# Another order of the parts in the step that runs six transformer layers

## What was changed

Only the order changes, and with it the shifts of some parts and the lists that say who follows whom in a bank. On TensorE the first products of the feed-forward (hidden 0, 1, 2) all run at shift 3, ahead of scores of tile 0, which moves from shift 2 to shift 1. The two halves of the output projection are apart: tile 1 closes a step at shift 2, tile 0 comes two parts later at shift 3. V's projections stand on either side of the turn and the variance behind the mean. The three other engines' lists follow, and w1 of the next layer is fetched a step earlier, after the copies of V.

```diff
--- before.py
+++ after.py
@@ -237,10 +237,10 @@
 
 
         PJ = [("sin_k1", 1), ("vev0", 1), ("vev1", 1), ("sin_q0", 0), ("sin_q1", 0), ("sin_k0", 0)]
-        TB = [("ev_k1", 2), ("evP0", 2), ("evP1", 2), ("ev_q0", 1), ("ev_q1", 1), ("ev_k0", 1)]
-        SB = [("msk0", 2), ("msk1", 2), ("evO0", 2), ("evO1", 2)]
-        F6 = [("res", 3), ("add2", 4), ("gat1", 3)]
-        F7 = [("gat0", 4), ("gat2", 4), ("cen", 3), ("fsd", 3), ("norm", 3)]
+        TB = [("evP0", 2), ("evP1", 2), ("ev_q0", 1), ("ev_q1", 1), ("ev_k0", 1), ("ev_k1", 1)]
+        SB = [("msk1", 2), ("evO0", 2), ("evO1", 2), ("msk0", 1)]
+        F6 = [("add2", 4), ("gat1", 3), ("res", 2)]
+        F7 = [("cen", 3), ("fsd", 3), ("norm", 3), ("gat0", 3), ("gat2", 3)]
 
         def vacated(pe, u, banks, own):
 
@@ -453,11 +453,11 @@
 
                 reload(st, 0, next_part, "q")
                 reload(st, 0, next_part, "k")
-                reload(st, 3, next_w1)
                 reload(st, 2, next_wo)
                 reload(st, 3, next_w2)
                 reload(st, 0, next_part, "v")
                 run(values, 1)
+                reload(st, 2, next_w1)
                 ahead(st, 3, next_fv)
                 ahead(st, 3, next_tab)
 
@@ -749,7 +749,7 @@
             def hidden(u, j):
 
                 pe.wait_ge(S["aff"], u.n + 1)
-                if j == 1 and u.b == 0:
+                if j == 0 and u.b == 0:
                     pe.wait_ge(S["w1_in"], 16 * u.layer + 16)
                 vacated(pe, u, (F7, F6, F7)[j], f"gat{j}")
                 m = FFP[j]
@@ -777,31 +777,31 @@
                     if u is not None:
                         part(u, *args)
 
-                run(scores, 2, 0)
-                run(hidden, 4, 0)
-                run(turn, 2, "k1")
+                run(scores, 2, 1)
                 run(project, 1, "k1")
-                run(hidden, 4, 2)
-                run(scores, 2, 1)
-                run(out_proj, 3, 0, True)
-                run(out_proj, 3, 1, False)
+                run(out_proj, 3, 0, False)
+                run(down, 4)
+                run(mean, 3)
                 run(project, 1, "v0")
-                run(down, 4)
+                run(turn_p, 2, 0)
+                run(variance, 3)
                 run(project, 1, "v1")
-                run(mean, 3)
-                run(turn_p, 2, 0)
+                run(spread, 3)
+                run(turn_p, 2, 1)
                 run(project, 0, "q0")
-                run(turn_p, 2, 1)
+                run(turn, 1, "q0")
+                run(hidden, 3, 0)
                 run(attend, 2, 0)
-                run(turn, 1, "q0")
-                run(variance, 3)
+                run(turn, 1, "q1")
                 run(project, 0, "q1")
-                run(spread, 3)
-                run(turn, 1, "q1")
                 run(attend, 2, 1)
                 run(turn, 1, "k0")
+                run(hidden, 3, 2)
+                run(hidden, 3, 1)
+                run(scores, 1, 0)
                 run(project, 0, "k0")
-                run(hidden, 3, 1)
+                run(turn, 1, "k1")
+                run(out_proj, 2, 1, True)
 
             pe.wait_ge(S["pads"], 68)
             for l in range(LAYERS):
@@ -1123,38 +1123,38 @@
                     if u is not None:
                         part(u, *args)
 
-                run(cosine, 1, "k0")
                 run(sine, 1, "k0")
-                run(mask_add, 2, 0)
-                run(gate, 4, 0)
-                run(row_max, 2, 0)
-                run(gate, 4, 1)
+                run(mask_add, 2, 1)
+                run(row_max, 2, 1)
+                run(row_sum, 2, 0)
+                run(residual, 3)
                 run(cosine, 1, "k1")
-                run(mask_add, 2, 1)
+                run(row_inv, 2, 0)
                 run(sine, 1, "k1")
-                run(row_max, 2, 1)
-                run(gate, 4, 2)
-                run(residual, 3)
-                run(row_sum, 2, 0)
-                run(row_inv, 2, 0)
+                run(norm_max, 1, "q")
+                run(centre, 3)
+                run(row_sum, 2, 1)
                 run(add_down, 4)
-                run(row_sum, 2, 1)
                 run(row_inv, 2, 1)
-                run(centre, 3)
                 run(norm_inv, 1, "q")
+                run(rstd, 3)
                 run(norm2, 1, "k0")
+                run(normal, 3)
                 run(norm2, 1, "k1")
                 run(norm_max, 1, "k")
                 run(cosine, 0, "q0")
                 run(sine, 0, "q0")
                 run(norm_inv, 1, "k")
                 run(norm2, 0, "q0")
-                run(rstd, 3)
-                run(normal, 3)
+                run(gate, 3, 0)
                 run(cosine, 0, "q1")
                 run(sine, 0, "q1")
                 run(norm2, 0, "q1")
-                run(norm_max, 0, "q")
+                run(gate, 3, 1)
+                run(mask_add, 1, 0)
+                run(gate, 3, 2)
+                run(row_max, 1, 0)
+                run(cosine, 0, "k0")
 
             dve.wait_ge(S["pads"], 68)
             for l in range(LAYERS):
@@ -1360,7 +1360,7 @@
 
                 act.wait_ge(S["cen"], u.n + 1)
                 if u.earlier(1):
-                    act.wait_ge(S["hid2"], u.n)
+                    act.wait_ge(S["hid1"], u.n)
                 nc.scalar.activation(fq, fc, ACT.Square).then_inc(S["fsq"], 1)
 
             def f_sqrt(u):
@@ -1408,34 +1408,34 @@
 
                 run(x_shift, 0)
                 reload(st, 0, "q")
-                run(gelu, 4, 1)
-                run(gelu, 4, 0)
-                run(turned, 2, "k1")
+                run(x_high, 0)
+                run(exps, 2, 0)
                 run(square, 1, "k1")
-                run(x_high, 0)
-                run(gelu, 4, 2)
+                run(f_shift, 3)
+                run(exps, 2, 1)
                 run(norm_sqrt, 1, "q")
-                run(exps, 2, 0)
+                run(f_square, 3)
                 reload(st, 0, "k")
                 run(v_out, 1, 0)
-                run(exps, 2, 1)
-                run(f_shift, 3)
+                run(f_sqrt, 3)
+                run(p_out, 2, 0)
                 run(v_out, 1, 1)
-                run(f_square, 3)
-                run(p_out, 2, 0)
+                run(p_out, 2, 1)
+                run(affine, 3)
                 run(square, 0, "q0")
-                run(p_out, 2, 1)
+                run(turned, 1, "q0")
+                run(norm_sqrt, 1, "k")
+                run(gelu, 3, 0)
+                run(o_out, 2, 0)
                 reload(st, 0, "v")
-                run(norm_sqrt, 1, "k")
-                run(o_out, 2, 0)
-                run(turned, 1, "q0")
-                run(f_sqrt, 3)
+                run(turned, 1, "q1")
                 run(square, 0, "q1")
-                run(turned, 1, "q1")
-                run(affine, 3)
                 run(o_out, 2, 1)
                 run(turned, 1, "k0")
+                run(gelu, 3, 2)
+                run(gelu, 3, 1)
                 run(square, 0, "k0")
+                run(turned, 1, "k1")
 
             for l in range(LAYERS):
                 for b in range(BATCH):
@@ -1532,20 +1532,20 @@
 
                 reload(st, 0, split_part, "q", w_next)
                 run(add, 1, "k0")
-                run(less_max, 2, 0)
+                run(less_max, 2, 1)
+                run(p_norm, 2, 0)
                 run(x_low, 0)
-                run(less_max, 2, 1)
+                run(p_norm, 2, 1)
                 reload(st, 0, split_part, "k", w_next)
-                run(p_norm, 2, 0)
-                run(p_norm, 2, 1)
                 run(scale, 1, "q0")
                 run(scale, 1, "q1")
                 run(add, 1, "k1")
+                run(scale, 1, "k0")
                 reload(st, 0, split_part, "v", w_next)
-                run(scale, 1, "k0")
+                run(scale, 1, "k1")
                 run(add, 0, "q0")
-                run(scale, 1, "k1")
                 run(add, 0, "q1")
+                run(less_max, 1, 0)
 
             for l in range(LAYERS):
                 for b in range(BATCH):
```

## What the kernel has to compute

```python
def attn_layer(x, Wqkv, qs, ksc, Wo):
    qkv = x @ Wqkv
    q, k, v = jnp.split(qkv, 3, -1)          # 16 heads of 64
...
    q = l2norm(q) * qs
    k = l2norm(k) * ksc
    q = q * cos * scale + rotate_half(q) * sin * scale
    k = k * cos * inv + rotate_half(k) * sin * inv
    out = local_attention(q, k, v)           # windows of 32, each looks at 64 keys
    return out @ Wo

def ffn_layer(x, g, bln, W1, b1, W2, b2):
    mu = x.mean(-1, keepdims=True)
    var = ((x - mu) ** 2).mean(-1, keepdims=True)
    xn = (x - mu) / jnp.sqrt(var + 1e-05) * g + bln
    a, gate = jnp.split(xn @ W1 + b1, 2, -1)
    return a * jax.nn.gelu(gate, approximate=False) @ W2 + b2

for i in range(6):
    x = attn_layer(shift_tokens(x), Wqkv[i], q_scale[i], k_scale[i], Wo[i]) + x
    x = ffn_layer(shift_tokens(x), ln_g[i], ln_b[i], W1[i], b1[i], W2[i], b2[i]) + x
```

## The kernel as it stood

| what | value |
|---|---|
| time, median of three | 2141.07 us (2140.65 to 2147.79) |
| the profiled execution's own time | 2138.37 us |
| its span | 2136.3 us |
| TensorE busy | 1831.9 us, 86% |
| VectorE busy | 1533.2 us, 72% |
| ScalarE busy | 1489.7 us, 70% |
| GpSimd busy | 1368.6 us, 64% |
| chain that ended last | PE 74%, issue 10%, ACT 6%, DVE 6%, POOL 2% |

### Profiler output for the unedited kernel

The page is one execution under the profiler, slowest core; times in us unless marked ns, Lnnn a source line. Parts: engine busy times, 40 slices in busy tenths (PEclk is TensorE's granted clock), DMA queues, the critical chain, the costliest instruction groups (busy, mean ns, idle before and its releaser), DMA issues.

```text
span 2136.3 us, 77002 instructions
## 1 busy us (share of the span) xinstructions
PE 1831.9 (86%) x33532; PEld 1522.3 (71%) x33532; DVE 1533.2 (72%) x2331; ACT 1489.7 (70%) x1895; POOL 1368.6 (64%) x681
## 2 busy tenths in 40 slices
PE   6688874799888989899898889888989898898987
PEld 5455553677777777777777778777878777777775
DVE  3688854777677767777777777776777777687762
ACT  2799963577676767767676767777767677677763
POOL 1355424676777676777667776767776677667661
PEclk8899996899999989999999999998999999899997
DMA  3000001131323231323223232314132222323130
GB/s 113 35 1 1 2 1 42 41 80 43 82 59 86 55 75 41 92 53 78 63 53 73 59 86 55 76 40 105 40 92 49 62 73 65 70 53 73 42 86 9
DMA packets 70572, 123.06 MB, mean 58 GB/s; under 512 B 15902, under 2 KB 17950, under 8 KB 69854
## 3 DMA queue, kind: packets, MB, share of 16 engines
q1 hardware_dynamic: 70238, 118.14, 22.8%
HBM read 21.09 MB, written 2.62 MB: 11 GB/s over the span
## 4 chain that ended last, share of the span: by engine, by line
PE 74%; issue 10%; ACT 6%; DVE 6%; POOL 2%; DMA 0%; DVEq 0%; SPq 0%; ACTq 0%; POOLq 0%
PE ps L669 10%; PE ps L709 9%; PE ps L722 8%; PE ps L657 8%; PE ps L661 7%; PE ps L658 7%; PE ps L683 6%; PE ps L759 6%; PE ps L693 4%; DVE arena L1020 3%; PE ps L771 3%; PE ps L745 2%; PE ps L730 1%; ACT arena L1192 1%; ACT arena L1199 1%
## 5 line engine op out<-in xcount | busy, mean ns | idle before, releaser
L1495 POOL TENSOR_TENSOR arena<-arena 128x1024 f32<-128x1024 f32 x192 | 455.6, 2373 | 179.6 <-DVE arena L1020 179.6
L1008 DVE TENSOR_TENSOR arena<-ps,tab 128x1024 f32<-128x1024 f32 x192 | 235.0, 1224 | 261.3 <-PE ps L669 194.8
L1502 POOL TENSOR_TENSOR arena<-arena 128x1024 f32<-128x1024 f32 x192 | 363.6, 1904 | 83.8 <-DVE arena L1045 83.8
L657 PE MATMUL ps<-w_hi,x_hi 128*128 128x512 f32 x576 | 271.5, 471 | 131.5 <-DVE arena L1020 120.2
L1300 ACT ACTIVATE arena<-ps 128x1024 f32<-128x1024 f32 x192 | 196.6, 1024 | 242.7 <-PE ps L661 242.7
L1508 POOL TENSOR_TENSOR arena<-arena 128x1024 f32<-128x1024 f32 x96 | 182.8, 1904 | 180.1 <-DVE arena L1059 180.1
L1326 ACT ACTIVATE arena<-ps 128x1024 f32<-128x1024 f32 x192 | 196.7, 1025 | 75.7 <-PE ps L669 75.7
L658 PE MATMUL ps<-w_lo,x_hi 128*128 128x512 f32 x576 | 243.9, 423 | 0.0
L669 PE MATMUL ps<-consts,arena 128*128 128x128 f32 x1536 | 232.1, 300 | 5.9 <-issue 4.7
L657 PEld LDWEIGHTS ps<-w_hi,x_hi 128*128 128x128 f32 x576 | 116.1, 202 | 165.6 <-DVE arena L1020 98.8
L1020 DVE TENSOR_TENSOR arena<-ps,tab 128x1024 f32<-128x1024 f32 x192 | 233.0, 1214 | 0.0
(11 more groups left out here) (133 smaller groups left out, 3680.4 us busy)
## 6 DMA issues: line engine op xcount, KB each, us to landing
arena<-arena SPq DMA_DIRECT2D x672, 128.0 KB, 2.4
arena<-arena SPq DMA_DIRECT2D x96, 64.0 KB, 2.4
arena<-w_qk SPq DMA_DIRECT2D x10, 512.0 KB, 3.8
arena<-w_att SPq DMA_DIRECT2D x6, 512.0 KB, 3.6
wo<-w_att SPq DMA_DIRECT2D x24, 128.0 KB, 3.0
w<-w_ffn SPq DMA_DIRECT2D x6, 341.0 KB, 3.8
tables<-arena SPq DMA_DIRECT2D x1, 1536.0 KB, 5.1
tab<-tables SPq DMA_DIRECT2D x6, 256.0 KB, 2.9
```

Source lines behind the costliest of these rows:

```text
L657: pe.matmul(p_ps[:, 512 * c:512 * c + 512], hi, w_hi[:, w], start=True, stop=False)
L1008: nc.vector.tensor_tensor(rotated[f].rearrange("p (h d) -> p h d", d=DH), p_ps.rearrange("p (h d) -> p h d", d=DH), rep(tab[u.layer % 2][: ...
L1495: nc.gpsimd.tensor_tensor(rotated[f], rotated[f], sines[int(f[1])], ALU.add).then_inc(S["add_" + f], 1)
L1502: nc.gpsimd.tensor_tensor(r, r, rep(ninv[f], 2, DH), ALU.mult).then_inc(S["scl_" + f], 1)
```

## On the chip

Run time went down by 4.2%.

The changed kernel took 2053.73 us (median of four, 2040.52 to 2058.2) against 2141.04 us, a ratio of 0.9575 with an interval of 0.9526 to 0.9623: 4.25% faster. The time lies under the predicted range. The profiled execution took 2040.52 us, its span is 2038.7 us; the one before took 2138.37 us with a span of 2136.3 us.

What follows compares the result with a forecast made beforehand. TensorE's waiting was taken to set the 36.4 us step: 2.15 us removed, 2.1 us of new waits, so -2 to -5 us over 48 steps, and -6 us in the drain, giving 2130 us, range 2075 to 2190.

Steps and rivals of the forecast that it cites:

- q1's wait: TensorE, q1's projection behind q0's: the wait for VectorE to read the single projection buffer, 2.15 us a step, should go.
- The new waits: TensorE in each step: waits the new order brings, 2.1 us back for the 2.15 us removed.
- the down product behind the residual: TensorE, behind the second output half: 4.1 us and 0.3 us to start, against 3.4 us of work, 1.0 us waiting.
- v0 behind the sine of k1: TensorE, V's first projection: cosine, reciprocal and sine, 2.7 us, against down and mean with 2.1 us, 0.6 us waiting.
- two shorter ones: TensorE: v1 waiting for v0's copy, and the turn of the second probabilities, together 0.5 us.
- The drain: End of the kernel: the last unit's feed-forward ends earlier, -6 us.
- issue: TensorE, within the many small products of scores and attention: 10% of the chain, left as it is.
- The table load: ScalarE: one table load fewer, claimed to be off the path.

## Afterwards

### Why the prediction was wrong

The prediction said 2130 us, 2075 to 2190, little changed. The kernel took 2053.73 us, ratio 0.9575 (0.9526 to 0.9623).

**The main cause of the gain.** In the kernel before, the cosine of q0 writes a buffer that the turn of q0 of the unit before reads. That turn stood behind the first half of attention, so VectorE sat idle, cosine and sine came late, and q1's projection waited 2.16 us in every step of 36.6 us. The change has the turn directly behind q0's projection. Moving that turn ahead of attention in the old order, and with it only the small products of the variance and the copies on ScalarE that belong there, took the time to 2040.9 us (ratio 0.9541, 0.9516 to 0.9567), all that the whole change gave. Giving q0 two buffers in the old order and moving nothing took it to 1997.27 us (0.9357, 0.9302 to 0.9412). Putting the turn back behind attention in the new order, and q1's turn behind q1's projection, took it to 2203.22 us, 3.1% slower than the kernel before. The gain has two parts of about the same size: TensorE waits less, and with the long pause gone its clock falls less often, so that the same work takes less time.

**That q1's wait would go was right; the reason given was not.** The prediction said that q1's projection waited 2.15 us because it stood close behind q0's and shared the projection buffer, and that the change puts attention and a turn between them. Both stood between them already. The wait of TensorE named the sine; one step further back, VectorE's row for the cosine named a turn on TensorE: 2.38 us of idle time "<-PE ps L669" near 1233 us. That row was not followed. It leads to the wait for a buffer; the run with two buffers shows that no other order was needed.

**The new waits: right in kind, too large.** Forecast were waits of the down product behind the residual (1.0 us), v0 behind the sine of k1 (0.6 us) and two shorter ones (0.5 us), 2.1 us a step together, which just ate the 2.15 us. Measured were 0.75, 0.32 and 0.13 us, 1.2 us together. For the down product the chain mask, maximum, sum, residual had been summed to 4.1 us and 0.3 us to start; it took 3.9 us, began 0.1 us after the projection beside it, and the down product followed 0.15 us after its end. V0's wait had been summed from a cosine, a reciprocal and a sine, 2.7 us, behind the start of the down product; the sine ended 2.2 us after that start (1207.41 to 1209.63 us). Of the two shorter waits, v1's came in 4 of 35 steps, and the turn of the second probabilities hardly waited (0.7 us in 35 steps for its input). TensorE's idle time thus fell by 0.95 us a step, from 3.9 to 2.9 us, where a fall of 0.05 us was forecast. Over 48 steps that is an estimated 46 us.

**The step that failed most: the work itself was taken to cost the same.** The prediction summed waits alone. TensorE's busy time a step fell from 32.7 to 31.4 us with equal products, and the granted clock between 700 and 1900 us rose from 0.93 to 0.99 of 2.4 GHz. Over the whole profiled execution TensorE's busy time fell by 52.0 us (1831.9 to 1779.9), of the 97.6 us by which the span became shorter. The four small products that spread the norm's scale, which stand right behind q1's projection and so close behind the pause, show it. In the kernel before, from 700 to 1900 us:

```profile
L745 PE MATMUL ps<-consts,arena 128*128 128x128 f32 x132 | 32.3, 394 | 0.0
```

In the changed kernel, where they no longer follow that pause:

```profile
L745 PE MATMUL ps<-consts,arena 128*128 128x128 f32 x136 | 21.1, 278 | 0.0
```

And in the old order with four idle products in the pause, where they stand as before:

```profile
L745 PE MATMUL ps<-consts,arena 128*128 128x128 f32 x136 | 20.8, 276 | 0.0
```

In the old order the granted clock fell to its lower level, 1.2 GHz, 29 times between 700 and 1900 us, that is in 32.8 steps, for 157 us together; 24 of these falls began in the 2.2 us pause before q1's projection or within 1.4 us of its end. In the new order it fell 7 times in 35.0 steps, for 27 us together. The Trainium skill, page "TensorE: Matmul & The Clock Gate", section "HAM oscillation — how this bites in real kernels", says of a matmul kernel that each wait for data throttled TensorE again, so that the work behind it started cold. The trace agrees in kind: 24 of 29 falls at the pause, and 394 against 278 ns. How much of the time is the clock's was measured by filling the pause of the old order with four products that nobody reads: 2093.33 us against 2138.58 for the kernel before beside it, ratio 0.9806 (0.9757 to 0.9855), at a granted clock of 0.98. As an estimate that is a lower bound, since the idle products took 2.3 us a step and removed only 1.7 us of idle time (3.9 to 2.2 us). By the busy time the clock's part of the change is an estimated 52 of 98 us, about half, if all of the shorter busy time is the clock's; the rest, 46 us, is idle time. In the new order with the turn put back, the same filling gave 20 us (2203.22 to 2182.83), so the clock's share depends on the order; how it depends stays open.

**The drain gave almost nothing.** The forecast was 6 us for the last unit's earlier end. From the last projection's last products to the end the profiled execution took 73.0 us before and 71.8 us after, 1.1 us less. From the first projection to the last it took 1735.3 us before and 1639.1 us after, 96.2 us less, so the gain lies in the steps.

**The loss named "issue" was left as it was, and it stayed.** TensorE's pauses in which it waits for nothing that the profile shows took 1.6 us a step before (51.8 us over 32.8 steps) and after (57.4 us over 35.0 steps).

**The table load was put off the path, and no run speaks against it.** ScalarE loads one table fewer a step in the changed kernel. The kernel before with the turn of q0 ahead of attention loads four tables a step and the changed kernel three, and the first is not slower: 2040.9 against 2053.73 us. No run changed the loads alone.

### What to carry to other kernels

When an engine waits in every step, follow the wait back through the other engines until a row names work of the waiting engine itself: here TensorE waited for VectorE, which waited for a part that TensorE had later in its own list. Such a loop is opened by moving that one part ahead (4.6%) or, where there is room, by a second buffer (6.4%), before the whole order is changed. The Trainium skill, page "Perfetto Trace Analysis", section "Optimization Strategy", says that the same gap repeating can mean that there is too little memory for the next tile; here one more buffer of 128x1024 took the repeating gap of 2.16 us to 0.0.

### What the runs showed of the hardware

- With a pause of 2.2 us in every step TensorE's clock fell to 1.2 GHz 29 times in 32.8 steps, 24 times in that pause or within 1.4 us of its end: the granted clock was 0.93 with it and 0.98 with the pause filled or removed in the same order. But the length of the pause alone doesn't set it: in the new order with the turn put back the pause was 2.5 us and the clock 0.95.
- Work without use can pay: four idle products in the pause, 2.3 us a step, made the old kernel 1.9% faster (0.9806, 0.9757 to 0.9855).
- TensorE also pauses where it waits for nothing that the profile shows, most of all within the long runs of small products of scores and attention: 41 times in 32.8 steps of the old order, 1.3 us in the mean, and up to 2.7 us in the new one. They took more where TensorE waited less for data: 1.6 us a step in the old order and 1.9 us with two buffers for q0 in it (69.1 us over 35.8 steps), 1.6 us in the new order and 0.9 us with the late turn in it (29.1 us over 31.7 steps). Why stays open.
